# A mixture-of-experts kernel: the tile step's pieces shifted by a step on each engine, ranks summed on TensorE, fixed work of the last turns spread

## The diff under test

The y copy and the multiplication come first in VectorE's step, and rows_lo stands behind the tail work; ScalarE evicts the rows one step later, behind the columns of the tail. ScalarE's columns and row ids and TensorE's ids products come a step after what they read. The chunks begin at step 15. A rank over all blocks is summed in PSUM: one matmul with `before` and one with `ones` for each block, whose picks are broadcast to all later blocks; the scans on VectorE go. The sums over experts use a padded tile in place of copies, the tile one-hot compares with multiples of 128, and pieces of the routing, of the weight split and of the first roots change their slots.

```diff
-CONSTS = 15
+CONSTS = 19
 CHUNK = 8
 NCHUNK = TOPK * NT // CHUNK
 NCA = TOPK * NA // CHUNK
 SPLIT_ORDER = (6, 7, 0, 1, 2, 3, 4, 5)
 SPLIT_IT = IPB
-CHUNK_STEP = 17
+CHUNK_STEP = 15
+PAD = 4
...
-        ranks_a = [ps_acc[0][:, 0, RB * P + i * P:RB * P + (i + 1) * P] for i in range(2)]
-        ranks_b = [ps_acc[1][:, 1, i * NT * E:(i + 1) * NT * E] for i in range(2)]
+        ps_ranks_a = ps_acc[0][:, 0, RB * P:RB * P + (NA + 1) * E]
+        ps_ranks_b = ps_acc[1][:, 1, 0:(NT + 1) * E]
...
                 gather(n, zn_dram[0:NA * P, :])
-            for i in range(3):
-                tail_root(i)
+                if n >= 1:
+                    tail_root(n - 1)
...
-            def ranks(phase):
-
-                pe.wait_ge(picked_ready, phase)
-                flat = (picked[:, 0:NA, :], picked[:])[phase - 1].rearrange("p n e -> p (n e)")
-                place = (ranks_a, ranks_b)[phase - 1]
-                pe.matmul(place[0], before[:], flat, start=True, stop=True)
-                pe.matmul(place[1], ones[:], flat, start=True, stop=True).then_inc(ranks_psum, 1)
+            def ranks_open(place, blocks):
+
+                pe.matmul(place.rearrange("p (n e) -> p n e", e=E), ones[:], picked[:, NT:NT + 1, :].to_broadcast([P, blocks + 1, E]),
+                          start=True, stop=False)
+
+            def ranks_later(place, m, blocks):
+
+                pe.matmul(place[:, (m + 1) * E:].rearrange("p (n e) -> p n e", e=E), ones[:],
+                          picked[:, m:m + 1, :].to_broadcast([P, blocks - m, E]), start=False, stop=False)
+
+            def ranks_close(place, blocks):
+
+                pe.matmul(place, before[:], picked[:, 0:blocks + 1, :].rearrange("p n e -> p (n e)"), start=False, stop=True
+                          ).then_inc(ranks_psum, 1)
 
             def ids_of_phase_a(half):
 
@@ -823,7 +835,11 @@
                         if i == GROUPS - 1 and j % 2 == 1:
                             row_work(it, low, j // 2)
                             if low == ITERS - 2 and j == HPI - 1:
-                                ranks(1)
+                                pe.wait_ge(picked_ready, 1)
+                                ranks_open(ps_ranks_a, NA)
+                                for m in range(NA):
+                                    ranks_later(ps_ranks_a, m, NA)
+                                ranks_close(ps_ranks_a, NA)
...
+                if j == 9:
+                    pe.wait_ge(z_t_ready, 2 * TAIL_BANKS)
+                    ranks_open(ps_ranks_b, NT)
+                    for m in range(NA):
+                        ranks_later(ps_ranks_b, m, NT)
                 if j == 10:
-                    ranks(2)
-                if CHUNK_STEP <= j < CHUNK_STEP + NCHUNK:
-                    ids_of_phase_b(j - CHUNK_STEP)
-            for c in range(NTA + 2 - CHUNK_STEP, NCHUNK):
-                ids_of_phase_b(c)
+                    pe.wait_ge(picked_ready, 2)
+                    for m in range(NA, NT):
+                        ranks_later(ps_ranks_b, m, NT)
+                    ranks_close(ps_ranks_b, NT)
+                if 0 <= (c := j - CHUNK_STEP - 1) < NCHUNK:
+                    ids_of_phase_b(c)
...
-            for j in range(-LOOK, NTA + 2):
-                tile_step(tile_a(j + 1), tile_a(j), tile_a(j + LOOK), True)
-                if 0 <= j <= 2:
-                    tail_columns(0, j)
-                if 5 <= j <= 7:
-                    tail_columns(1, j - 5)
-                if j == 10:
+            tile_step(None, None, tile_a(0), True)
+            for j in range(1 - LOOK, NTA + 2):
+                tile_step(tile_a(j + 1), tile_a(j), None, True)
+                if 1 <= j <= 3:
+                    tail_columns(0, j - 1)
+                if 6 <= j <= 8:
+                    tail_columns(1, j - 6)
+                tile_step(None, None, tile_a(j + LOOK) if j < 0 else tile_a(j + LOOK - 1) if j > 0 else None, True)
+                if j == 11:
                     act.wait_ge(gap_ready, 1)
                     act.activation(comb[1][:], tmp[:], ACT.Exp).then_inc(gap_exp, 1)
-                if CHUNK_STEP <= j < CHUNK_STEP + NCHUNK:
-                    row_ids(j - CHUNK_STEP)
-            for c in range(NTA + 2 - CHUNK_STEP, NCHUNK):
-                row_ids(c)
+                if 0 <= (c := j - CHUNK_STEP - 1) < NCHUNK:
+                    row_ids(c)
...
             def split_weights(k, i):
 
                 e = SPLIT_ORDER[k]
-                if i == 1:
+                if i == 0:
                     dve.wait_ge(raw_loaded[k], 16)
                     dve.tensor_copy(gu_hi[:, e, :], gu_raw[:, min(e, E - 3), :]).then_inc(gu_hi_ready, 1)
-                if i == 2:
+                if i == 1:
                     dve.wait_ge(gu_hi_ready, k + 1)
                     dve.tensor_tensor(gu_lo[:, min(e, E - 3), :], gu_raw[:, min(e, E - 3), :], gu_hi[:, e, :],
                                       ALU.subtract).then_inc(gu_lo_ready, 1)
...
-            def scan_step(pair, blocks, a, shift):
-                dve.tensor_copy(pair[1 - a][:, 0:shift, :], pair[a][:, 0:shift, :])
-                done(dve.tensor_tensor(pair[1 - a][:, shift:, :], pair[a][:, shift:, :], pair[a][:, :blocks - shift, :], ALU.add))
-
-            def ends_of(ends, count):
-
-                done(dve.tensor_copy(ends[0][:], count[:]))
-                a, shift = 0, 1
-                while shift < E:
-                    dve.tensor_copy(ends[1 - a][:, 0:shift], ends[a][:, 0:shift])
-                    done(dve.tensor_tensor(ends[1 - a][:, shift:], ends[a][:, shift:], ends[a][:, :E - shift], ALU.add))
-                    a, shift = 1 - a, 2 * shift
+            def ends_of(count):
+
+                done(dve.tensor_copy(ends[0][:, PAD:], count[:]))
+                for a, shift in ((0, 1), (1, 2), (0, 4)):
+                    done(dve.tensor_tensor(ends[1 - a][:, PAD:], ends[a][:, PAD:], ends[a][:, PAD - shift:PAD + E - shift], ALU.add))
...
-                if slot == 1:
-                    done(dve.tensor_tensor(rank_a[:], rank_a[:], scan_a[0][:], ALU.subtract))
-                    scan_step(scan_a, NA, 0, 1)
+                rank = rank_a[:, 0:NA, :]
                 if slot == 2:
-                    scan_step(scan_a, NA, 1, 2)
-                    scan_step(scan_a, NA, 0, 4)
+                    over_a = work_a[:, 0].rearrange("p n e -> p (n e)").rearrange("p (e n) -> p e n", e=E)
+                    dve.wait_ge(ranks_copied, 1)
+                    done(dve.tensor_scalar(done_e[:], rank_a[:, NA, :], -float(P - 1), None, ALU.add))
+                    done(dve.tensor_tensor(over_a, done_e[:].unsqueeze(2).to_broadcast([P, E, NA]), tokens_over[:, 0:NA].unsqueeze(1).to_broadcast([P, E, NA]), ALU.is_gt))
...
+                if slot == 15:
+                    slot_one_hot_a(3)
+                    ids_hot_a(3)
...
             def tail(j):
 
                 if j == -4:
+                    res_normalise(0, halves_last[0])
+                if j == -3:
                     res_normalise(1, halves_last[1])
-                if j == -3:
+                if j == -2:
                     res_again(0, halves_last[0], slice(TAIL_MIX, MID))
-                if j == -2:
+                if j == -1:
                     res_again(1, halves_last[1], slice(MID, NT))
-                if j == -1:
                     normalise(in_zn, acc, slice(TAIL_MIX, MID), NB + 4).then_inc(norm_done, 1)
...
                     first_best(0, late)
+                    take_out(late)
                 if j == 10:
-                    take_out(late)
                     best(1, late)
                     first_best(1, late)
                     join_picks(late)
                     dve.tensor_tensor(tmp[:], top[:, 1, :], top[:, 0, :], ALU.subtract).then_inc(gap_ready, 1)
                 if j == 11:
                     dve.wait_ge(ranks_psum, 2)
-                    done(dve.tensor_copy(scan[0][:], totals))
-                    scan_step(scan, NT, 0, 1)
-                    scan_step(scan, NT, 1, 2)
-                if j == 12:
-                    scan_step(scan, NT, 0, 4)
-                    scan_step(scan, NT, 1, 8)
-                    scan_step(scan, NT, 0, 16)
-                if j == 13:
-                    done(dve.tensor_tensor(left_e[:], scan[1][:, NT - 1, :], done_e[:], ALU.subtract))
+                    done(dve.tensor_copy(rank_b[:].rearrange("p n e -> p (n e)"), ps_ranks_b))
+                    done(dve.tensor_tensor(left_e[:], rank_b[:, NT, :], done_e[:], ALU.subtract))
                     done(dve.tensor_tensor(over[:], left_e[:].unsqueeze(2).to_broadcast([P, E, NT]), tokens_over[:].unsqueeze(1).to_broadcast([P, E, NT]),
                                            ALU.is_gt))
                     done(dve.tensor_reduce(tiles_e[:], over[:], AXX, ALU.add))
-                    ends_of(ends_e, tiles_e)
-                    done(dve.tensor_tensor(left_e[:], ends_e[1][:], tiles_e[:], ALU.subtract))
```

(118 more changed lines are left out.)

1 line of the change is left out of this document (removed).

## The computation

```python
x = L0_attn_x                                  # (4, 1024, 128), f32
x = x + layernorm(attention(layernorm(x)))     # 16 heads of 8; softmax(y y^T / sqrt(8)) @ x, then @ weight (2048 x 128)
x = x + layernorm(ffn(layernorm(x)))
# ffn, 8 experts, top 2, 512 inner columns:
h = x + layer_norm(x, ln1_g, ln1_b) @ attn_w.T
t = layer_norm(h, ln2_g, ln2_b)
top_vals, top_idx = top_k(t @ gate_w.T, 2);  rw = softmax(top_vals)
for e in range(8):
    out += comb[:, e] * ((silu(t @ gate_proj[e].T) * (t @ up_proj[e].T)) @ down_proj[e].T)
return h + out
```

## Baseline

| | |
|---|---|
| time, median of 3 (us) | 1418.81 (1417.43 to 1420.92) |
| profiled execution: its time, its span (us) | 1417.85, 1416.1 |
| mean granted clock of TensorE | 0.954 |
| busy over the span | PE 89%, ACT 81%, DVE 79%, POOL 20% |
| chain of waits, by engine | PE 77%, DVE 10%, ACT 5%, issue 4% |
| first expert stage, us from the span's start | about 1067 to 1231 |
| its wait of ScalarE's row eviction (L1114) for TensorE's row transpose (L934) | 83.6 us, 28 times |
| its wait of VectorE's rows_lo (L1528) for ScalarE's eviction (L1114) | 65.3 us, 24 times |
| an ids product for the last batch (L872, eight matmuls) | 0.77 us |
| one-hot of the slots, of the tiles, block ids (L1360, L1364, L1543) | 1.22, 0.54, 0.54 us |

### Profiler output for the unedited kernel

One profiled execution on the slowest core, in us unless ns is written; L12 is line 12 of the kernel. 1 busy time (PEld: TensorE's weight loads), 2 busy tenths in 40 slices (PEclk: granted clock), 3 DMA queues, 4 the chain that ended last, 5 costly groups with the idle time before them and its releaser, 6 DMA issues.

```text
span 1416.1 us, 22468 instructions
## 1 busy us (share of the span) xinstructions
PE 1262.4 (89%) x6793; PEld 975.9 (69%) x6794; DVE 1113.8 (79%) x2362; ACT 1148.6 (81%) x2029; POOL 278.2 (20%) x298
## 2 busy tenths in 40 slices
PE   2999999999999999999999999999976766599970
PEld 1677777777777777777777777777654655488860
DVE  6788888889999899988988999899995354534338
ACT  5999999999999999999999999998853342266645
POOL 6000000001011110110101011010013432366644
PEclk9999999999999999999999999999996897799995
DMA  4731111242211113111121311111120100011125
GB/s 125 267 126 36 49 34 35 70 146 66 63 54 46 38 34 105 47 35 38 39 50 34 97 41 49 38 34 38 34 99 12 51 27 14 15 42 47 46 59 153
DMA packets 63367, 86.18 MB, mean 61 GB/s; under 512 B 9536, under 2 KB 38336, under 8 KB 63136
## 3 DMA queue, kind: packets, MB, share of 16 engines
q1 hardware_dynamic: 58720, 75.60, 18.6%
q0 software_dynamic: 4544, 9.32, 2.3%
HBM read 62.40 MB, written 21.43 MB: 59 GB/s over the span
## 4 chain that ended last, share of the span: by engine, by line
PE 77%; DVE 10%; ACT 5%; issue 4%; DMA 2%; POOL 1%; SPq 0%; DVEq 0%; ACTq 0%; POOLq 0%
PE ps_acc L742 46%; PE ps_acc L754 7%; PE ps_s L706 7%; PE ps_s L926 7%; PE ps_acc L912 5%; ACT e_full L1061 2%; PE ps_acc L905 2%; DVE acc L1221 2%; DVE e_lo L1479 2%; DVE stats L1168 1%; DVE acc L1178 1%; PE ps_acc L760 1%; PE ps_acc L934 1%; DVE z_t L1360 1%; ACT e_hi L1069 1%
## 5 line engine op out<-in xcount | busy, mean ns | idle before, releaser
L1061 ACT ACTIVATE e_full<-ps_s 128x1024 f32<-128x1024 f32 x512 | 523.5, 1042 | 37.1 <-PE ps_s L706 33.9
L742 PE MATMUL ps_acc<-e_hi,val_hi 128*128 128x512 f32 x1024 | 431.8, 422 | 3.1 <-DVE acc L1221 3.1
L1069 ACT ACTIVATE e_hi<-e_full 128x1024 fp32r<-128x1024 f32 (+1 forms) x512 | 409.8, 867 | 0.0
L742 PE MATMUL ps_acc<-e_lo,val_hi 128*128 128x512 f32 x1024 | 403.4, 394 | 0.0
L742 PE MATMUL ps_acc<-e_hi,val_lo 128*128 128x512 f32 x1024 | 402.2, 393 | 0.0
L1476 DVE TENSOR_TENSOR e_lo<-e_full,e_hi 128x1024 fp32r<-128x1024 f32 x256 | 312.9, 1222 | 48.3 <-ACT e_hi L1069 46.6
L1479 DVE TENSOR_TENSOR e_lo<-e_full,e_hi 128x1024 fp32r<-128x1024 f32 x256 | 312.2, 1219 | 0.0
L742 PEld LDWEIGHTS ps_acc<-e_hi,val_hi 128*128 128x128 f32 x1024 | 193.3, 189 | 93.5 <-issue 56.0
L742 PEld LDWEIGHTS ps_acc<-e_hi,val_lo 128*128 128x128 f32 x1024 | 193.6, 189 | 45.2
L742 PEld LDWEIGHTS ps_acc<-e_lo,val_hi 128*128 128x128 f32 x1024 | 194.1, 190 | 32.6
L1474 DVE CAST e_hi<-e_full 128x512 fp32r<-128x512 f32 x256 | 107.7, 421 | 54.5 <-ACT e_full L1061 43.2
(11 more groups left out here) (232 smaller groups left out, 1308.2 us busy)
## 6 DMA issues: line engine op xcount, KB each, us to landing
stack_l<-xt_dram SPq DMA_DIRECT2D x128, 128.0 KB
stack_r<-xt_dram SPq DMA_DIRECT2D x256, 64.0 KB
xt_dram<-staged SPq DMA_DIRECT2D x12, 512.0 KB, 6.0
w_head<-w_attn SPq DMA_DIRECT2D x64, 64.0 KB, 1.8
gu_raw<-gu_w SPq DMA_DIRECT2D x8, 512.0 KB, 4.0
val_hi<-xn_dram SPq DMA_DIRECT2D x6, 512.0 KB, 3.8
val_lo<-xn_dram SPq DMA_DIRECT2D x6, 512.0 KB, 4.9
x_sb<-x SPq DMA_DIRECT2D x4, 512.0 KB, 6.5
```

The costliest lines, as they stand in the source:

```text
L742: last = pe.matmul(ps_acc[j % 2][:, half, :], v[val][:, s, :], e[ring][:, 2 * side + half, :], start=(i == 0 and side == 0 and n == 0), st ...
L1061: act.activation(e_full[:, slot % 2, 2 * side:2 * side + 2, :], ps_s[:, 2 * side:2 * side + 2, :], ACT.Exp, scale=SCALE, accum_out=z_sum[j ...
L1069: act.activation(e_hi[g % RING][:, units, :], e_full[:, slot % 2, units, :], ACT.Copy).then_inc(hi_act, 1)
```

## Measured

New time over old: 0.9579, so faster.

The changed kernel takes 1359.4 us (1358.72 to 1360.03) against 1419.1 us (1417.43 to 1420.92) for the kernel before: ratio 0.9579, 95% interval 0.9562 to 0.9596. That is 59.7 us less. The profiled execution has a span of 1358.1 us (1416.1 us before), at a mean granted clock of 0.970 (0.954 before).

What follows compares the result with a forecast made beforehand. In the first expert stage no engine was full; waits in a ring across engines bound it. Savings of 10 + 21 + 5 + 4 - 3 + 1 = 38 us gave 1381 us, between 1367 and 1398 us.

Steps and rivals of the forecast that it cites:

- the chunk steps: Eight first-stage steps with one-hots, row ids and ids product: 9.65 us each to some 4.2 us, about 21 us saved.
- the start of the stage: Remaining pieces shifted to other slots, judged at the first expert stage's beginning: worth 1 us.
- the steps with a late gather: First-stage steps that wait for a late gather, 7.8 us: perhaps 1.5 us saved each, about 5 us in all.
- The ring of the plain step: First expert stage: down product waits for y's copy behind rows_lo; 4.27 to 3.2 us a step, about 10 us saved.
- The clock: TensorE's clock, 0.67 in chunk steps, staying lower as part of a loss to about 1424 us; no gain priced.
- Ranks and scans: Scans removed from VectorE save about 4 us; some 34 and 18 small matmuls cost TensorE about 3 us.
- The way to the other side: VectorE waiting for ScalarE's next step closes a longer ring, clock low, extra matmuls: about 1424 us; chance of slower 0.02.

## Afterwards

### Why the forecast had the direction right and the size wrong

The main cause of the 59.7 us is that two rings across engines were broken in the first expert stage, not that work was removed. A ring is a loop of waits, through data and through the order of each engine, that comes round once in a step. One ran through ScalarE's eviction of the next rows and the copy of y, the other through a chunk's one-hots, its row ids and its ids product. With both reorderings undone and all else of the change kept, the kernel took 1418.96 us, which is the kernel before (0.9990, interval 0.9978 to 1.0003). With only the ids product put back into its own step it took 1382.38 us, with only the old order of the tile pieces 1392.56 us.

The forecast was 38 us. Against the trace its largest miss is in the chunk steps, 12 us; the start of the stage was missed by 5 us and the steps with a late gather by 4 us.

- The ring of the plain step: the mechanism was right, the sum partly by luck. The forecast said that the next down product waits for the copy of y, which stood behind rows_lo and so behind ScalarE's eviction of rows that TensorE had transposed last. It gave 3.2 us for 4.27 us in some ten steps, about 10 us. From the copy of y of tile 5 to that of tile 16 the whole change did save 10.3 us (52.3 to 42.0 us). But only six of these eleven steps take 3.0 to 3.3 us. Four take 4.1 to 4.7 us, two of them with transposes and gating of the last batch on TensorE, and one with 17 matmuls for the ranks. And 3.6 us of the 10.3 us come from one long step that the forecast did not price, 9.55 us before and 5.99 us now. The kernel before with the copy of y moved ahead of rows_lo, and nothing else, took 1408.82 us, where the kernel before took 1419.24 us. The Trainium skill, in "PSUM — Partial Sum Buffer", section "Engine vs sequencer instructions", says that the queues of ScalarE and VectorE are strictly first in, first out. The trace agrees: in the kernel before, a down product that ended at 1183.06 us was copied only at 1185.83 us, behind the rows_lo that started at 1185.62 us.

- The chunk steps: this is the term that was mis-sized. The forecast took 4.2 us a step and 21 us saved in all. The eight steps from tile 16 to tile 24 took 56.6 us and now take 23.4 us, 33.2 us saved; eight of 4.2 us would have taken 33.6 us. Two things were wrong in the 4.2 us. The step had been put together as 3.3 us on VectorE and 3.6 us on TensorE, and then 0.6 us was put on top for which no reason was given; in the trace VectorE waits 0.2 us, and chunk steps take 3.2 to 3.5 us with rows and 3.0 us once no rows are left. The ids product was taken at its 0.77 us of before, when it had been run at a lowered clock; at the full one it takes 0.50 us. Also, with the chunks from step 15 the last two steps hold none, and take 1.9 and 1.7 us. That was no gain in itself: with the chunks from step 17, as before, the same eight steps took 24.8 us and the kernel 1359.57 us.

- The clock: named in the forecast only as a way to lose, and not priced as a gain. Two rows of TensorE in the kernel before, a chunk's ids product with the wait ahead of it and the down product behind it:

```profile
1188.48 0.77 PE L872 MATMUL ps_s<-tile_ids,z_t 128*128 128x92 bf16 x8 [3.73 <-ACT tile_ids L1093]
...
1190.30 1.92 PE L912 MATMUL ps_acc<-down_sb,inner_t 128*128 x8
```

  Before, TensorE waited 3.7 us for each of the first four row ids and had a mean granted clock of 0.67 there, a mix of its two levels 1.2 and 2.4 GHz; the down product after such a wait took 1.92 us. Now it is busy for 19.60 of 20 us, the clock is 1.00, and the product takes 1.06 us. With TensorE's wait in the kernel before filled by twelve matmuls whose result nobody reads, the clock there was 1.00 too and the kernel took 1413.26 us, 6.2 us less than without them; the eight chunk steps took 49.2 us in place of 56.6 us. So with the ring still closed the lowered clock cost about 7 us of these steps. How much of the 33.2 us is the clock's once the ring is gone, no run shows. The Trainium skill, in "TensorE: Matmul & The Clock Gate", section "HAM oscillation — how this bites in real kernels", tells of a loop whose waits throttle the engine again in each turn, so that each burst starts at the low clock. The run with the waits filled agrees, with a clock of 1.00 for 0.67 and 7.70 us for 9.65 us in a step.

- The steps with a late gather: forecast 1.5 us each and 5 us in all. The step that was priced fell from 7.82 to 6.17 us, 1.65 us, and the stretch from tile 0 to tile 5 by 8.9 us. One step alone, that from tile 2 to tile 3, gives 3.9 us (8.40 to 4.49 us): before, TensorE waited 0.73 us for a gather in it and took 1.92 us for the down product, and now it waits for none and takes 1.06 us. The next two give 1.6 and 2.1 us, and the first two 1.3 us together, which the forecast did not count.

- Ranks and scans: forecast 4 us won on VectorE, 3 us lost on TensorE. Everything apart from the two reorderings, the ranks among it, is worth 0.5 us together when it stands beside the old orders. No run took the ranks alone, so what they are worth alone stays open.

- The start of the stage: forecast 1 us, in the trace 5.6 us up to the first copy of y. With both reorderings undone 4.4 us of them were still there, so they belong to the pieces shifted before that point. The trace names the one that matters: the first gate and up product of the stage, in the kernel before,

```profile
1067.91 0.79 PE L926 MATMUL ps_s<-gu_hi,rows_hi 128*128 x1 [5.01 <-DVE rows_lo L1528]
```

  and in the changed kernel:

```profile
1061.69 0.79 PE L942 MATMUL ps_s<-gu_hi,rows_hi 128*128 x1 [0.37 <-issue]
```

  Before, VectorE's first rows_lo (1067.51 us) stood behind a normalisation of the last batch, `res_normalise(0, ...)`, although its rows had been evicted by 1062.3 us; the change puts that normalisation behind it, and rows_lo starts at 1060.91 us. No run took this piece alone. In the run with both reorderings undone this gain was cancelled by chunk steps that took 4.6 us longer, from chunks that begin at step 15 beside the old orders. With the new orders the start step of the chunks changes nothing (1359.57 us), so 4 to 5 of the 59.7 us are probably the start's. That is an estimate.

- The way to the other side, a longer ring through ScalarE's next step: it exists, since VectorE's rows_lo does wait for ScalarE, 34.5 us in the stage. But in the chunk steps that wait is 0.2 us and TensorE has no gap behind it. It showed its length only when the ids product was put back in its own step: 6.40 us a step.

### What to carry to other kernels

Where no engine of a stage is full and a step takes far longer than its busiest engine, write down the ring: for each instruction the one that it waits for, and the ones that stand ahead of it in its engine's order for no reason. Move what others wait for to the front of the step, and let its readers lag by a step. Here each move gave a part (the order 36.6 us and the lag 26.4 us, each taken alone), and only both gave steps of 3.4 us: with the lag alone they took 7.0 us, because the lagging row ids were still queued behind this step's evictions. When such a ring is priced, price the steps at the clock that the busy engine will then be granted, not by the durations it had while it waited.

### What the hardware showed that I had not expected

- Twelve useless matmuls, 2.98 us together, put ahead of each of eight ids products of the kernel before, where TensorE waits, made the kernel 6.2 us faster: the granted clock of that stretch rose from 0.67 to 1.00.
- With the ids product in its own step, TensorE stands idle for 0.46 us between the ids product that it had waited for and the next transpose, although nothing that the profile shows holds it; the cause is open. In the changed kernel, where the ids product has no wait ahead of it, the same two groups stand 0.59 us apart from start to start (1151.87 and 1152.46 us), in this run 0.95 us (1153.53 and 1154.48 us). The gap is in the ring of 6.40 us.
- 34 matmuls with a broadcast operand for the last ranks took 1.51 and 0.71 us for two groups of sixteen and 0.28 and 0.27 us for the two single ones. They are not free where TensorE has no wait: the step from tile 8 to tile 9, which holds the first seventeen, took 4.34 us, and the step before it, in which TensorE has no wait either, 3.06 us.
